# Writing out the loop over pairs of rows and the embedding loops of a small transformer block

## The diff under test

Both kinds of loop become Python loops, so that every row and every turn is written into each engine's stream with constant row numbers, wait counts and addresses. The rows have no loop register any more, so three engines' extra semaphore increments ahead of register waits (hold) are dropped. The wait of the looped rows for all 32 embeddings becomes one for the row's own. Work, tiles and order within the streams stay as they were.

```diff
-        def hold(eng):
-            eng.sem_inc(held[eng.engine], 1)
-
-        def over_rows(eng, iteration):
-            for b in range(4):
-                iteration(Row(b, b % 2, False))
-            with eng.Fori(2, BATCH // 2 - 1) as pair:
-                iteration(Row(2 * pair, 0, True))
-                iteration(Row(2 * pair + 1, 1, True))
-            for b in range(BATCH - 2, BATCH + 2):
-                iteration(Row(b, b % 2, False))
+        def over_rows(iteration):
+            for b in range(BATCH + 2):
+                iteration(Row(b))
...
-        def embed_turns(eng, row, r, turn_of):
+        def embed_turns(row, r, turn_of):
             if row is FILL[1] and r in EMBED_AT:
-                with eng.Fori(*EMBED_AT[r]) as turn:
+                for turn in range(*EMBED_AT[r]):
                     for i in range(TURN):
                         turn_of(turn, i, r)
-
-        def row_done(n):
-            return n + 1 if isinstance(n, int) else BATCH
...
                     await_count(sp, s_ready, STEPS * (n - 2) + UNIT_BANKS * (g + 1))
-                    hold(sp)
...
                     pool.wait_ge(exp_done, STEPS * n + PAIR_BANKS * (pair + 1))
-                    hold(pool)
...
                 dve.wait_ge(m_ready, STEPS * row.b + r + 1)
-                hold(dve)
```

More of the change, by code:

```diff
@@ L243, in build, with __init__ @@
         shift1_done = sem("shift1_done")
-        held = {e: sem(f"held_{n}") for n, e in (("sp", mybir.EngineType.SP), ("pool", mybir.EngineType.Pool),
-                                                 ("dve", mybir.EngineType.DVE))}
         class Row:
-            def __init__(self, b, parity, looped):
-                self.b, self.parity, self.looped = b, parity, looped
+            def __init__(self, b):
+                self.b = b
             def has(self, d):
-                return self.looped or 0 <= self.b + d < BATCH
+                return 0 <= self.b + d < BATCH
             def par(self, d):
-                return (self.parity + d) % 2
-        def is_row(n, number):
-            return isinstance(n, int) and n == number
+                return (self.b + d) % 2
         def await_count(eng, semaphore, value):
-            if not isinstance(value, int) or value > 0:
+            if value > 0:
                 eng.wait_ge(semaphore, value)
-        def hold(eng):
-            eng.sem_inc(held[eng.engine], 1)
-        def over_rows(eng, iteration):
-            for b in range(4):
-                iteration(Row(b, b % 2, False))
-            with eng.Fori(2, BATCH // 2 - 1) as pair:
-                iteration(Row(2 * pair, 0, True))
-                iteration(Row(2 * pair + 1, 1, True))
-            for b in range(BATCH - 2, BATCH + 2):
-                iteration(Row(b, b % 2, False))
-        FILL = [Row(-2, 0, False), Row(-1, 1, False)]
-        def embed_turns(eng, row, r, turn_of):
+        def over_rows(iteration):
+            for b in range(BATCH + 2):
+                iteration(Row(b))
+        FILL = [Row(-2), Row(-1)]
+        def embed_turns(row, r, turn_of):
             if row is FILL[1] and r in EMBED_AT:
-                with eng.Fori(*EMBED_AT[r]) as turn:
+                for turn in range(*EMBED_AT[r]):
                     for i in range(TURN):
                         turn_of(turn, i, r)
-        def row_done(n):
-            return n + 1 if isinstance(n, int) else BATCH
         def weight_bank(row, r):
@@ L414, in iteration @@
                     sp.wait_ge(out_ready, n + 1)
-                    sp.dma_start(out_rows[n] if isinstance(n, int) else
-                                 out_rows[bass.ds(n, 1)].rearrange("o p t c -> (o p) t c"),
-                                 out_sb[:]).then_inc(out_stored, 16)
+                    sp.dma_start(out_rows[n], out_sb[:]).then_inc(out_stored, 16)
             for row in FILL:
@@ L425, in _ @@
                          stack[0][QK_ROWS:ALL_ROWS, :, :, :].bitcast(F32)).then_inc(bias_copied, 16)
-            over_rows(sp, iteration)
+            over_rows(iteration)
             sp.wait_ge(out_stored, 16 * BATCH)
@@ L464, in diagonals @@
                     ins.then_inc(masked, 1)
-                    if not is_row(n, LAST):
+                    if n != LAST:
                         add_tails(pool, n, pair)
@@ L471, in add_out_bias @@
                     await_count(pool, res_done, n)
-                    pool.wait_ge(h_done, row_done(n))
-                    pool.tensor_tensor(h_bo[:], h_all[:, n, :, :] if isinstance(n, int) else
-                                       h_all[:, bass.ds(n, 1), :, :].rearrange("p o t c -> p (o t) c"),
+                    pool.wait_ge(h_done, n + 1)
+                    pool.tensor_tensor(h_bo[:], h_all[:, n, :, :],
                                        bo_bc[:, :].unsqueeze(1).broadcast_to([P, T, C]),
@@ L509, in _ @@
             iteration(FILL[1])
-            over_rows(pool, iteration)
+            over_rows(iteration)
         @block.scalar
@@ L517, in tanh_row @@
                 act.wait_ge(emb_ready, b + 1)
-                dst = (h_all[:, b, :, :].rearrange("p t c -> p (t c)") if isinstance(b, int) else
-                       h_all[:, bass.ds(b, 1), :, :].rearrange("p o t c -> p (o t c)"))
-                act.activation(dst, m_bank[i % 2][:, 0:T * C], ACT.Tanh).then_inc(h_done, 1)
+                act.activation(h_all[:, b, :, :].rearrange("p t c -> p (t c)"), m_bank[i % 2][:, 0:T * C], ACT.Tanh).then_inc(h_done, 1)
             act.preload_act_table_set("exp_and_others")
@@ L609, in first_layernorm @@
                     for t in (2 * c, 2 * c + 1):
-                        h = (h_all[:, n, t, :] if isinstance(n, int) else
-                             h_all[:, bass.ds(n, 1), t, :].rearrange("p o c -> p (o c)"))
-                        ins = act.activation(x2[:, t, :, :], h.unsqueeze(1).broadcast_to([P, 2, C]), ACT.Identity,
+                        ins = act.activation(x2[:, t, :, :], h_all[:, n, t, :].unsqueeze(1).broadcast_to([P, 2, C]), ACT.Identity,
                                              bias=shift1[:, t:t + 1], scale=rstd1[:, t:t + 1])
@@ L644, in iteration @@
                 for r in range(STEPS):
-                    embed_turns(act, row, r, tanh_row)
+                    embed_turns(row, r, tanh_row)
                     if row is FILL[1] and r == max(EMBED_AT):
@@ L657, in _ @@
             iteration(FILL[1])
-            over_rows(act, iteration)
+            over_rows(iteration)
         @block.vector
@@ L704, in one_hot @@
                     part = [first <= EMBED_AT[r][0] < last for first, last in CODE_PARTS].index(True)
-                    codes = code_part[part][:, :, bass.ds((b - TURN * CODE_PARTS[part][0]) * SEQ, SEQ)]
+                    first = (b - TURN * CODE_PARTS[part][0]) * SEQ
+                    codes = code_part[part][:, :, first:first + SEQ]
                     dve.wait_ge(part_loaded[part], 16)
@@ L799, in first_statistics @@
                     for t in range(T):
-                        src = (h_all[:, n, t, :] if isinstance(n, int) else
-                               h_all[:, bass.ds(n, 1), t, :].rearrange("p o c -> p (o c)"))
                         if t == 0:
-                            dve.wait_ge(h_done, row_done(n))
-                        ins = dve.bn_stats(bn1[:, t, :], src)
+                            dve.wait_ge(h_done, n + 1)
+                        ins = dve.bn_stats(bn1[:, t, :], h_all[:, n, t, :])
                     ins.then_inc(bn1_done, 1)
@@ L832, in last_tails @@
             def last_tails(row, d, pair):
-                if is_row(row.b, LAST - d):
+                if row.b + d == LAST:
                     add_tails(dve, LAST, pair)
@@ L840, in iteration @@
                 for r in range(STEPS):
-                    embed_turns(dve, row, r, one_hot)
+                    embed_turns(row, r, one_hot)
                     for d, name, c in jobs_at(DVE_JOBS, r):
@@ L858, in _ @@
             iteration(FILL[1])
-            over_rows(dve, iteration)
+            over_rows(iteration)
         @block.tensor
@@ L1029, in iteration @@
                 for r in range(STEPS):
-                    embed_turns(pe, row, r, embed)
+                    embed_turns(row, r, embed)
                     max_scores(row, r)
@@ L1044, in _ @@
             pe.wait_ge(bias_copied, 16)
-            over_rows(pe, iteration)
+            over_rows(iteration)
 TABLE_LOADS = 4
```

## The computation

```python
h = tanh(concat(emb1[x // 128], emb2[x % 128]) @ W.T + b)
a = layernorm(h)
q, k, v = a @ Wq, a @ Wk, a @ Wv               # 8 heads of 32
wei = q @ k.T / sqrt(32) + slope[head] * (s - t)
wei = softmax(where(s <= t, wei, -inf))
h = h + (wei @ v) @ Wo + bo
h = h + layernorm(h) @ weight.T + bias
```

## Where the time went without the edit

| what | before |
|---|---|
| time, median of 3 runs | 1032.0 us (1031.73 to 1033.17) |
| profiled execution, span | 1029.3 us |
| TensorE matmul busy | 903.5 us (88%) |
| VectorE busy | 765.0 us (74%) |
| ScalarE busy | 699.9 us (68%) |
| GpSimd busy | 692.7 us (67%) |
| instructions in the profile | 27039 |
| DMA of instructions, queues q14 and q8 | 79 packets, 0.65 MB and 17 packets, 0.28 MB |

### Profiler output for the unedited kernel

One profiled execution on the slowest core, in us unless ns is written; L12 is line 12 of the kernel. 1 busy time (PEld: TensorE's weight loads), 2 busy tenths in 40 slices (PEclk: granted clock), 3 DMA queues, 4 the chain that ended last, 5 costly groups with the idle time before them and its releaser, 6 DMA issues.

```text
span 1029.3 us, 27039 instructions
## 1 busy us (share of the span) xinstructions
PE 903.5 (88%) x7495; PEld 637.8 (62%) x7495; DVE 765.0 (74%) x3072; ACT 699.9 (68%) x1540; POOL 692.7 (67%) x839
## 2 busy tenths in 40 slices
PE   2768999989989898998989898998989899899985
PEld 2656666656656565666657566665656566566653
DVE  3448888868778686877868687886868778688762
ACT  3335787867857576875758677675868767577673
POOL 7003888876858587785868678585868858588850
PEclk8867999999989898998989899898989989899997
DMA  5636555555535454552545455354545535455400
GB/s 189 214 83 144 135 125 124 126 119 119 123 79 129 92 124 111 128 124 69 129 102 124 100 129 128 74 124 103 124 95 129 129 77 123 109 124 115 99 8 11
DMA packets 84776, 116.18 MB, mean 113 GB/s; under 512 B 30852, under 2 KB 34500, under 8 KB 83908
## 3 DMA queue, kind: packets, MB, share of 16 engines
q1 hardware_dynamic: 84680, 115.25, 47.6%
HBM read 9.09 MB, written 4.26 MB: 13 GB/s over the span
## 4 chain that ended last, share of the span: by engine, by line
PE 71%; issue 10%; DVE 8%; ACT 5%; SPq 2%; DMA 2%; DVEq 1%; ACTq 0%; POOL 0%; POOLq 0%
PE m_bank L901 18%; PE o_bank L936 15%; PE s_bank L919 14%; PE l_bank L949 6%; PE b_bank L1002 5%; DVE unused L724 3%; PE a_bank L981 3%; PE b_bank L1021 3%; ACT log_sum L576 2%; ACT probs L536 2%; PE a_bank L970 2%; PE a_bank L971 2%; DVE nm_parts L738 2%; SPq L404 1%; PE b_bank L1012 1%
## 5 line engine op out<-in xcount | busy, mean ns | idle before, releaser
L724 DVE CUSTOM_DVE_ANT_0 unused<-m_bank,causal 128x512 bf16<-128x512 f32 (+3 forms) x1024 | 457.2, 484 | 127.6 <-PE m_bank L901 105.7
L536 ACT ACTIVATE probs<-s_bank 128x512 f32<-128x512 f32 x640 | 370.4, 597 | 101.6 <-PE s_bank L919 98.4
L462 POOL TENSOR_SCALAR_AFFINE_SELECT probs<-probs 128x640 f32<-128x640 f32 (+2 forms) x384 | 173.0, 482 | 281.2 <-ACT probs L536 280.9
L901 PE MATMUL m_bank<-stack 98*128 98x512 f32 (+3 forms) x1024 | 313.8, 369 | 26.7 <-DVE row_max L724 18.1
L919 PE MATMUL s_bank<-stack 100*128 100x512 f32 (+3 forms) x1024 | 279.1, 335 | 20.4 <-ACT probs L536 20.3
L901 PEld LDWEIGHTS m_bank<-stack 98*128 98x128 f32 x1024 | 181.8, 198 | 172.8 <-DVE row_max L724 76.8
L343 POOL TENSOR_TENSOR tail<-probs 128x768 f32<-128x768 f32 x124 | 227.1, 1832 | 10.3
L919 PEld LDWEIGHTS s_bank<-stack 100*128 100x128 f32 x1024 | 189.6, 197 | 45.4 <-issue 18.2
L936 PE MATMUL o_bank<-probs,values 128*32 128x512 f32 (+3 forms) x2048 | 197.7, 460 | 2.1 <-DVE mixed L767 2.1
L346 POOL TENSOR_TENSOR tail<-tail,probs 128x512 f32<-128x512 f32 x124 | 159.0, 1282 | 9.7
L349 POOL TENSOR_TENSOR tail<-tail,probs 128x256 f32<-128x256 f32 x124 | 90.7, 731 | 9.7
(11 more groups left out here) (104 smaller groups left out, 1146.6 us busy)
## 6 DMA issues: line engine op xcount, KB each, us to landing
stack<-nat SPq DMA_DIRECT2D x768, 128.0 KB, 2.3
stack<-codes_scratch SPq DMA_DIRECT2D x3, 2048.0 KB, 9.7
out_dram<-out_sb SPq DMA_DIRECT2D x32, 128.0 KB, 2.2
probs<-codes_scratch SPq DMA_DIRECT2D x4, 256.0 KB, 6.7
probs<-codes_scratch SPq DMA_DIRECT2D x1, 1024.0 KB, 11.8
stack<-nm_rows SPq DMA_DIRECT2D x64, 16.0 KB
probs<-in_L_attn_Wq_dram SPq DMA_DIRECT2D x2, 64.0 KB, 4.4
probs<-in_L_attn_Wk_dram SPq DMA_DIRECT2D x2, 64.0 KB, 3.7
```

What stands on the lines that cost most here:

```text
L462: ins = pool.affine_select(out=part, in_=part, compare_op=ALU.is_ge, fill=0.0, base=0, pattern=[[0, width], [1, P]], channel_multiplier=-1)
L536: act.activation(probs[:, g, half, k, :], s_bank[idx % 2][:], ACT.Exp).then_inc(exp_done, 1)
L724: ins = dve.tensor_tensor_reduce(out=unused[:, r % 2, col:col + extent * P], in0=src[:, col:col + extent * P], in1=causal[:, SEQ - extent ...
L901: ins = pe.matmul(dst[:, col:col + extent * P], st[0:ALIBI_ROWS, 0, head, diag:diag + P], st[0:ALIBI_ROWS, 1, head, 0:extent * P], start=T ...
```

## A guess before measuring

The prediction took TensorE to bound the kernel in the steady state. It subtracted 56 us for the looped rows and 4 us for the embedding loops from 1032 us, giving 972 us, with a range from 963 to 986.

## Measured

Change in run time: -7.9%.

The changed kernel takes 950.1 us (949.5 to 955.1, 4 runs) against 1031.9 us (median of four runs): a ratio of 0.921, with an interval from 0.918 to 0.924. The profiled execution has a span of 948.1 us, 81.2 us less than the one of before.

What follows compares the result with a forecast made beforehand.

Steps and rivals of the forecast that it cites:

- The loop costs, and written-out rows show by how much: Loop over pairs: looped rows cost over 2 us more each than written-out rows, which take 26.4 and 26.0 us.
- The 27 periods between ... 769.23/27 = 28.5 us ... 56 us less: Rows between the written-out ends: 28.5 us each; at 26.4 us, 27 would take 713 us, not 769, so 56 less.
- A hole, and a lowered clock behind it: TensorE at nm_parts's transpose: idle 3.25 us, then 1.16 us for row_max, with the next weight-score matmuls at a slower pace.
- the first, of 2.9 us: VectorE ahead of nm_parts, once per pair: idle 2.9 us on nothing the profile shows, at 12 places, 34.8 us.
- I count 4 us: Four embedding loop entries, on the path to the first scores: 4 us gained, estimated from TensorE's one-hot waits (1.65, 1.87 us).
- The dropped semaphore increments ... are off the path: Extra semaphore increments dropped from the rows, with the constant addresses: off the path, no term in the sum.
- The longer straight code has to be brought in all the time: All rows: if fetching instructions stalled VectorE 2.9 us in each of 26 rows, about 1088 us; slower given 0.03.

## Looking back

### Why the direction was right and the time was outside the range

**The main cause.** VectorE's stream jumped back to the start of its loop over pairs of rows 12 times, and every return held it up, in two stalls that kept its next maximum 5.3 to 5.7 us away. TensorE, whose next matmul in order needed VectorE's result, stood still and then ran its next matmuls at a lower clock. With the rows written out in VectorE's stream alone the kernel took 949.3 us, as good as the whole change (950.1); with VectorE's loop kept and all others written out it took 1030.7 us against 1033.1 for the kernel before. Both are single executions, but the difference between them is many times the 6 us by which executions of the whole change differ.

**"The loop costs, and written-out rows show by how much": right.** The prediction compared the straight rows at both ends of the trace with the looped ones and expected all rows at 26.4 us. They came out at 26.34. A loop over groups of four rows, with 5 returns and not 12, took 988.5 us, 6.4 us less per return saved.

**"The 27 periods between ... 769.23/27 = 28.5 us ... 56 us less": the step that failed.** The prediction divided the stretch from 154.00 to 923.23 us by the rows in it, to get a looped row's time, and took the difference to a straight row as the gain. But this stretch has 26 rows, not 27. The prediction took the row that begins at 975.30 us for the last one, number 31; it is number 30, and row 31 begins at 998.86 us. Divided by 26, the looped rows took 29.6 us, and 26 x (29.6 - 26.4) = 83 us, which is about what the rows gave: from row 0 to row 30 the kernel went from 874.0 us to 790.3 us, 83.7 us less. The mechanism and the price of a straight row were right; the count was off by one, and the gain came out too small by one row's 26.4 us. With 26 rows the same sum gives 1032 - 83 - 4 = 945 us, and 949 without the 4 us that the embedding loops were not worth, against 950.1 measured. A check was at hand: read row by row, the twelve rows with a return took 32.7 to 33.8 us, 81 us together above their neighbours, and that contradicts 56. (The two idle times of the one hole that the prediction shows, 3.25 and 1.16 us, come to 53 us over twelve returns; that this is near 56 is chance, for it leaves out the slower matmuls.)

**"A hole, and a lowered clock behind it": right.** The granted clock over a row with a return was 0.90, and 1.00 in its neighbour without one, and after the change 1.00 from row 0 to row 30. At the hole that was read, the clock fell to half while TensorE stood still, from 521.6 to 524.85 us, and was back by 531. Of the 81.2 us between the profiled spans, 31.7 us are shorter busy time of the same matmuls and 49.5 us idle time; so over a third of the gain lies in matmuls that no longer ran at the lower clock. Of VectorE's two stalls the prediction saw only the first, of 2.9 us; its sum went by whole rows, so this did not enter.

**"I count 4 us" for the embedding loops: wrong, it is nothing.** With these loops kept and the extra increments out, the kernel took 949.1 us, and the whole change beside it 951.6. TensorE's waits at the four entries were 4.25, 3.73, 1.65 and 1.87 us before, and still 4.23, 2.24, 1.35 and 1.80 us with the loops written out: for the most part they were waits for one-hot tiles that VectorE had not come to, not prices of the loop. And the 1.9 us that went gave nothing, because the first scores then wait for a copy of the bias rows by DMA, 7.2 us before and 8.3 us after; row 0 did not come earlier, but 1.7 us later (0.6 us later in the second profiled execution).

**"The dropped semaphore increments ... are off the path": wrong by a little.** With the rows written out and the increments kept a row took 26.51 us, and 26.41 without them: 3 us in all. In the kernel before, the looped rows without a return took 26.4 to 26.5 us, so there too the increments can account for no more than about 0.1 us per row, 3 of the 83.7 us.

**"The longer straight code has to be brought in all the time": it is, but no stall follows.** This was the prediction's case for a slower kernel, with a stall in every row. Packets of instructions grew from 96 to 117 and from 0.93 to 1.45 MB, and they come all through the rows, but no stall of VectorE like that of a return is left. What the trace of before shows of a return is that a single packet of instructions falls into each of the two stalls, and that the stall ends 1.8 and 1.7 us after the packet has started. Packets are not marked with an engine, but with VectorE's rows alone written out the groups of three that stood at all twelve returns were gone. That the stall is the wait for those instructions was not tried by itself: no run kept the jump and took away the packets. The Trainium skill, "Runtime: NRT & Kernel Launch", section "Instruction fetch mechanics", states that instructions are prefetched in sequence, and that a taken branch whose target isn't held forces a DMA fetch before execution goes on. The packets in the stalls of 2.67 and some 2.2 us agree with that, and so does the straight code, which has no such stall.

**What stays open** is why the returns of the other streams cost so little. With VectorE's rows written out and the other four streams looping, TensorE's weight load of nm_parts waited on nothing visible for 1.2 us in all, against 41.2 us before, and no group of packets stood at the returns of those four: from 230 to 868 us there were 23 packets of instructions, about one to a row, against 51 before. So those streams seem to have gone back without bringing in instructions. With four rows to a turn, so bodies twice as long in every stream, queue q8 carried 50 packets in that stretch; it had carried none before, and none with VectorE's rows alone written out, so they belong to other streams. The length of a body may thus decide, but no run varied it for one stream alone.

### What to carry to other kernels

Look for places where an engine idles on nothing that the profile shows, once per turn of a loop; follow the chain there to the engine whose own loop instruction stands in it, and write out that engine's stream first, since it may hold the whole gain. Price such a change by one turn with the stall against one without, times the number of returns, and check this against the rate over the whole stretch with the rows counted to the end: where these two sums disagree, look for a miscount. A wait booked on a second engine at the same places and of the same length is often the first engine's delay seen again, not a second stall to remove.

### What the runs showed of the hardware

- A return of VectorE's loop came to two stalls, 2.67 us and some 2.2 us at the one read closely, with a packet of instructions in each, and to 5.3 to 5.7 us between two maxima at all twelve; four other streams that kept the same loop cost nothing to speak of (949.3 us with VectorE's rows alone written out). Going into the loop from the straight code ahead, and out of it, left no hole in TensorE's timeline.
- The clock made the price of a hole larger by half: in a row with 4.1 us more of idle time the matmuls took 2.3 us longer, at a granted clock of 0.90 over the row.
- The whole change varies by 6 us between executions (949 to 955 us), and two profiled ones of 948.1 and 953.8 us differ in the last rows. Windows of the first and of the second, from 870 to 948 us:

```profile
870.00:948.00 78.00, 61.33 (x504) 41.55 (x502) 41.95 (x153) 45.64 (x98) 38.59 (x51) 0.89 0.16 36
```

```profile
870.00:948.00 78.00, 65.00 (x489) 42.23 (x487) 40.61 (x149) 43.69 (x94) 38.45 (x51) 0.82 0.14 31
```

The second was granted 0.82 and not 0.89 there: 15 matmuls fewer took 3.7 us more. In this stretch the last rows run out; the clock first fell at 914 us in the first execution and at 889 in the second, and why it fell earlier there stays open.
